# A map of segment marks in a graph kernel: 2048 positions per row instead of 512 groups of four

## The diff under test

The layout of the map changes. A row now holds 2048 consecutive positions, four groups of 512, and 98 of the 128 rows are used (2048 x 98 = 200,704). So the marks of a group lie in one row, 512 columns wide, in the order of positions.

- `count`: row and column of a mark are now `position >> 11` and `position & 2047`, five instructions (one addition, two integer operations and two copies) where there were seven.
- `send`: the column numbers, the column one-hot and the map are 2048 wide. VectorE makes the one-hot in four instructions of 512 columns where there was one of 1568. Each of TensorE's four products has 512 columns where it had 392, and so have the zeros and the evictions.
- `max`: the copy on GpSimd and the semaphore `s_mark` are gone. TensorE does the four transposes and then one product of 512 columns for all the marks: column r of the identity, broadcast, is the weight (it picks row r of the map), and the map's columns of this group are what moves.

```diff
+MROW = 2048
...
-        marki = ph.sb("marki", [P, 5, NBLK], I32)
+        marki = ph.sb("marki", [P, 3, NBLK], I32)
...
-            v.tensor_scalar(marki[:, 1, :], marki[:, 0, :], 2, None, ALU.logical_shift_right).then_inc(s_mark, 1)
-            v.tensor_scalar(marki[:, 2, :], marki[:, 0, :], 9, None, ALU.logical_shift_right).then_inc(s_mark, 1)
-            v.tensor_scalar(marki[:, 3, :], marki[:, 0, :], 3, None, ALU.bitwise_and).then_inc(s_mark, 1)
-            v.wait_ge(s_mark, 4)
-            v.tensor_scalar(marki[:, 4, :], marki[:, 1, :], P - 1, None, ALU.bitwise_and).then_inc(s_mark, 1)
-            v.scalar_tensor_tensor(S.mark_c[:, 0:NBLK], marki[:, 2, :], float(G), marki[:, 3, :], ALU.mult, ALU.add)
-            v.wait_ge(s_mark, 5)
-            v.tensor_copy(S.mark_p[:, 0:NBLK], marki[:, 4, :])
+            v.tensor_scalar(marki[:, 1, :], marki[:, 0, :], 11, None, ALU.logical_shift_right).then_inc(s_mark, 1)
+            v.tensor_scalar(marki[:, 2, :], marki[:, 0, :], MROW - 1, None, ALU.bitwise_and).then_inc(s_mark, 1)
+            v.wait_ge(s_mark, 3)
+            v.tensor_copy(S.mark_p[:, 0:NBLK], marki[:, 1, :])
+            v.tensor_copy(S.mark_c[:, 0:NBLK], marki[:, 2, :])
...
-        MW = TE // MQ
+        MW = MROW // MQ
...
-        col = ph.sb("col", [P, TE])
+        col = ph.sb("col", [P, MROW])
...
-        hotc = ph.sbs("hotc", 2, [P, TE], BF16)
+        hotc = ph.sbs("hotc", 2, [P, MROW], BF16)
...
-            pool.iota(col[:], pattern=[[1, TE]], base=0, channel_multiplier=0,
+            pool.iota(col[:], pattern=[[1, MROW]], base=0, channel_multiplier=0,
...
-                    v.tensor_scalar(hotc[h][:], col[:], S.mark_c[:, m], None, ALU.is_equal).then_inc(s_hot[h], 1)
+                    for q in range(MQ):
+                        w = slice(q * MW, (q + 1) * MW)
+                        last = v.tensor_scalar(hotc[h][:, w], col[:, w], S.mark_c[:, m], None, ALU.is_equal)
+                    last.then_inc(s_hot[h], 1)
...
-        mark = ph.sbs("mark", NB, [P, W], BF16)
...
-                if s == 0:
-                    wait(pool, s_x[b], r)
-                    pool.tensor_copy(mark[b][:], S.marks[:, bass.ds(g * W, W)]).then_inc(s_mark[b], 1)
-                    return
...
-            runs(GT, [0, 3], NB, pool, step)
+            runs(GT, [3], NB, pool, step)
...
-                    pe.wait_ge(s_mark[b], r + 1)
...
-                        c = slice(k, W * P, W)
-                        pe.transpose(ps_x[b % 2][:, c], row[b][:, k, :], S.ident[:])
-                        last = pe.matmul(ps_k[b % 2][:, c], mark[b][:, k:k + 1].to_broadcast([P, P]), S.ident_b[:],
-                                         start=True, stop=True)
-                    last.then_inc(s_x[b], 1)
+                        pe.transpose(ps_x[b % 2][:, k:W * P:W], row[b][:, k, :], S.ident[:])
+                    pe.matmul(ps_k[b % 2][:, :], S.ident_b[:, bass.ds(r, 1)].to_broadcast([P, P]),
+                              S.marks[:, b * W * P:(b + 1) * W * P], start=True, stop=True).then_inc(s_x[b], 1)
```

More of the change, by code:

```diff
@@ L781, in max_phase @@
         ps_o = [ph.bank(f"ps_o{k}") for k in range(2)]
-        s_row, s_mark, s_x, s_down, s_run, s_o, s_back, s_out = (
-            ph.sems(n) for n in ("s_row", "s_mark", "s_x", "s_down", "s_run", "s_o", "s_back", "s_out"))
+        s_row, s_x, s_down, s_run, s_o, s_back, s_out = (
+            ph.sems(n) for n in ("s_row", "s_x", "s_down", "s_run", "s_o", "s_back", "s_out"))
         s_z = ph.sem("s_z")
@@ L2300, in program @@
         with ExitStack() as c2:
-            S.marks = sb(c2, "marks", [P, TE], BF16)
+            S.marks = sb(c2, "marks", [P, MROW], BF16)
             send_phase(nc, S, a)
```

## The computation

```
gathered = H[dst]                                  # 200000 x 128
agg = segment_max(gathered, src, num_segments=N)   # maximum over the edges of each source node
H_neigh = where(deg[:, None] > 0, agg, 0.0)
H_concat = concatenate([H, H_neigh], axis=1)
return H_concat @ W.T + b
```

## The kernel as it stood

| | |
|---|---|
| profiled execution, own time | 13491.28 us |
| its span | 13489.7 us |
| median of three runs | 13495.78 us |
| busy: TensorE, its weight loads | 9118.6, 7335.8 us |
| busy: VectorE, ScalarE, GpSimd | 8174.9, 4331.8, 9126.6 us |
| scatters of `send`, first to last start | 2853.9 to 5038.0 us |
| scans of `max`, first to last start | 5053.5 to 5789.1 us |

### Its profile

The page is one execution under the profiler, slowest core; times in us unless marked ns, Lnnn a source line. Parts: engine busy times, 40 slices in busy tenths (PEclk is TensorE's granted clock), DMA queues, the critical chain, the costliest instruction groups (busy, mean ns, idle before and its releaser), DMA issues. The chain is left out here.

```text
span 13489.7 us, 226628 instructions
## 1 busy us (share of the span) xinstructions
PE 9118.6 (68%) x54949; PEld 7335.8 (54%) x54950; DVE 8174.9 (61%) x20048; ACT 4331.8 (32%) x13907; POOL 9126.6 (68%) x9951
## 2 busy tenths in 40 slices
PE   4466666655555558879999999877777776444444
PEld 2255555544444437768888888554545465333333
DVE  6677777744444436657777777477777744333334
ACT  6633223211111115543333333455555532000002
POOL 9977777777777773356666666177777713777775
PEclk9987777765555559999999999999999977555555
DMA  5023333322222228857777777322222221122224
GB/s 194 0 41 49 49 49 50 49 60 75 74 74 74 73 63 277 279 172 198 197 197 197 197 196 189 66 56 56 56 56 56 56 25 53 52 53 53 52 53 57
DMA packets 2004093, 1307.44 MB, mean 97 GB/s; under 512 B 1477267, under 2 KB 1755599, under 8 KB 2003970
## 3 DMA queue, kind: packets, MB, share of 16 engines
q1 hardware_dynamic: 1679682, 604.85, 19.3%
q0 software_dynamic: 324288, 701.18, 19.0%
HBM read 939.12 MB, written 372.83 MB: 97 GB/s over the span
## 5 line engine op out<-in xcount | busy, mean ns | idle before, releaser
L1125 POOL DMA_INDIRECT edge_fs<-tab_a,edge_ix x1664 | 1575.7, 947 | 957.7 <-DVE edge_ix L1220 633.8
L2070 POOL DMA_INDIRECT edge_ys<-tab,edge_ix x1664 | 1579.9, 949 | 903.9 <-issue 506.8
L657 POOL DMA_INDIRECT by_src<-send_row,send_pl x1664 | 1678.5, 1009 | 515.6 <-issue 506.5
L1616 POOL DMA_INDIRECT edge_sv<-tab,edge_ix x1664 | 1592.5, 957 | 572.8 <-issue 427.5
L480 POOL DMA_INDIRECT records<-place_pl,place_place x1568 | 1606.6, 1025 | 516.7 <-issue 476.7
L2114 PE MATMUL edge_psA<-edge_ys,edge_oh 128*128 128x128 f32 x3328 | 861.2, 440 | 1259.1 <-DMA edge_ys<-tab,edge_ix 1238.5
L2114 PEld LDWEIGHTS edge_psA<-edge_ys,edge_oh 128*128 128x128 f32 x3328 | 740.8, 328 | 1379.5 <-issue 1128.1
L1731 PE MATMUL edge_psA<-edge_oh,edge_m 128*128 128x128 f32 x6656 | 951.3, 302 | 580.5 <-DVE edge_m L1712 580.2
L1731 PEld LDWEIGHTS edge_psA<-edge_oh,edge_m 128*128 128x128 f32 x6656 | 870.7, 211 | 651.2 <-DVE agg L1671 623.0
L2103 DVE TENSOR_TENSOR agg<-agg,edge_psA 128x128 f32 x1664 | 476.9, 287 | 1233.8 <-PE edge_psA L2114 1232.5
L1268 PE MATMUL edge_psH<-edge_fd,edge_ohT 128*128 128x256 f32 x3328 | 1021.6, 389 | 27.1 <-issue 19.7
(11 more groups left out here) (345 smaller groups left out, 24233.5 us busy)
## 6 DMA issues: line engine op xcount, KB each, us to landing
edge_fd<-tab_b SPq DMA_DIRECT2D x1664, 128.0 KB
max_row<-by_src SPq DMA_DIRECT2D x392, 256.0 KB, 3.9
running<-max_back POOLq DMA_DIRECT2D x392, 256.0 KB
records<-count_tmpl SPq DMA_DIRECT2D x64, 858.0 KB, 20.1
send_pl<-records SPq DMA_DIRECT2D x416, 132.0 KB, 2.4
edge_pl<-records SPq DMA_DIRECT2D x832, 50.0 KB
place_pl<-in_edge_attr SPq DMA_DIRECT2D x390, 100.0 KB
by_src<-send_row,send_pl POOLq DMA_INDIRECT x1664, 2.2
```

Of the source, the lines that this page charges most:

```text
L657: pool.indirect_dma_start(S.by_src[:], bass.IndirectOffsetOnAxis(ap=at, axis=0), row[b][:, k, :], None, bounds_check=bound, oob_is_err=Fal ...
L1125: pool.indirect_dma_start(rows[b % len(rows)][:, k, :], None, table[:], bass.IndirectOffsetOnAxis(ap=ix[b][:, k:k + 1], axis=0)).then_inc( ...
L1616: pool.indirect_dma_start(sv[b % NSV][:, k, :], None, S.tab_2[:], bass.IndirectOffsetOnAxis(ap=ix[b % NSV][:, k:k + 1], axis=0)).then_inc( ...
L2070: pool.indirect_dma_start(ys[b][:, k, :], None, table, bass.IndirectOffsetOnAxis(ap=ix[b][:, k:k + 1], axis=0)).then_inc(s_got[b], 16)
```

## Expected

Send was taken as bound by GpSimd's 1664 scatters, max by a scan, ScalarE and TensorE chain of 3.68 us per two groups. 13491.3 - 45 (send) - 33 (max) = 13413 us profiled, 13418 as median; range 13380 to 13475.

## Timing with the edit

The kernel now needs 0.84% less time.

The changed kernel takes 13377.34 us (median of four runs, 13372.99 to 13388.75), where the kernel before took 13492.13 (four runs beside it). The ratio is 0.9916, interval 0.9899 to 0.9933.

What follows compares the result with a forecast made beforehand.

Steps and rivals of the forecast that it cites:

- a late one: Send: scatter whose second need also meets the compare; forecast to end at 1.42 us instead of 1.88, 96 of them.
- rows of another phase: Place: trace rows where a scatter ends 0.86 us after one vector instruction although others follow; taken to hold for the pieces.
- Rivals 1 and 4: Send: lock never let go between pieces, +70 us, chance 0.12; second need waits for last piece, 0 us, chance 0.08.
- the prediction's own two needs: Send: a scatter needs the port about 0.12 us after its start and again 0.72 us later.
- the wait for the copy: Max: TensorE's wait for GpSimd's copy of the marks; its removal saves 0.03 us in two groups.
- GpSimd's copy itself: Max: GpSimd's copying of the marks, once off the loop, was to bring nothing beyond the wait.
- 196 x 3.68: Max: 3.68 us for two groups in two interleaved chains, 196 times, gives 721 of the window's 738 us.
- the middle, 0.135: Max: assumed us per transpose step, between 0.11 and 0.15; four steps take 0.54 us, 0.25 less than before.
- The product of 512 columns: Max: the single product of marks takes 0.377 us against 0.27, adding 0.11 us in two groups.
- Rivals 2 and 3: Max: no gain (DMA bound or transposes no faster), 13446, chance 0.17; TensorE clock falls, +235 us, chance 0.02.
- The load: Max: rows land in 3.9 us, four groups take 7.0 and the section about 1, leaving some 1.7 us.
- the best corner of the sum: Max: largest gain within the bounds, 53 us, at 0.11 us a transpose step; used for the range's lower end.

Runs made afterwards that it cites:

- e1: Kernel before with only send's long compare cut into four pieces of 392 columns: 13461.17 us, ratio 0.9964.
- e2: Changed kernel with send's compare of 2048 columns in one instruction instead of four: 13473.49 us, ratio 0.9974.
- e9: Kernel before without GpSimd's copy in max; the four products take the map's own column as weights: 13472.23 us, ratio 0.9984.
- e3: Changed kernel with GpSimd's copy and TensorE's wait for it put back in max, copied values unused: 13406.6 us, ratio 0.9928.
- e10: Changed kernel with four marks products alternating with the transposes, each writing every fourth column, without GpSimd's copy: 13428.16 us, ratio 0.9953.
- c1: The changed kernel run again, unaltered, for a second profile: 13382.36 us, ratio 0.9915.
- e6: Changed kernel with the next group's product of marks before the write-back of the group before, with its own semaphore: 13281.31 us, ratio 0.9841.

## Afterwards

### Why the prediction was wrong

**Send: right.** 45 us were forecast and 48 measured; the mean scatter is 980 ns (982 forecast), a late one ends at 1.39 us (1.42). That the port is let go between two pieces, read from rows of another phase, is shown by e1 and e2. Rivals 1 and 4 are out: the scatters end before the last piece does. Some of it was luck, because the earlier trace rows carried less than was read from them. By the prediction's own two needs the second fell at 1708.14 (1707.42 + 0.72), inside the L500 that ends at 1708.39, and the scatter ended at 1708.28 all the same. So it is in 285 of 291 lengthened scatters of place. The instructions of place held off the first need only, as rival 1 suspected, and the rows said nothing of the second.

**Max: the right direction, 33 us forecast and 64 measured.** Two steps of it failed.

The first: "So the wait for the copy is worth 0.03 us in two groups", and "GpSimd's copy itself, off the loop then, is worth nothing more". In the steady turn it was worth that. But I priced the edge from a turn in which all went well. Four times in max GpSimd is some 2.7 us late of itself, and through the copy behind the write this reached TensorE, about 4 us each with the slower clock after it. The copy was worth 19.4 (e9) to 21.0 us (e3) and not 6: 13 to 15 of the 31 us that are missing. The sum of the prediction showed the hole: 196 x 3.68 is 721 of 738 us, and the 17 that were over were not asked for.

The second is a term that was mis-sized: "Rows are still written to every fourth column, so I take the middle, 0.135". The step between transposes is 0.109, the low end of my bounds. Four steps of 0.135 instead of 0.109 to 0.115 are some 16 us, the other half of what is missing. What had made a pair slow came with the products of marks, which wrote to every fourth column (e10), and the prediction had charged it to the transposes. The removal of the gaps is worth 36.7 us, and four products made one only 5.5. The product of 512 columns, 0.38 us, and the handover were as forecast; the turn came out at 3.44 where 3.51 stood, within its bounds of 3.41 to 3.57.

Rivals 2 and 3 did not come: there is no wait for rows, and the clock stayed at 0.99. The load had more to spare than the prediction says, 7.0 - 3.9 - 1 = 2.1 us by its own terms and not 1.7; nothing hung on it. With the steady loop inside its bounds and the stalls missed, even the best corner of the sum (53 us in max) fell 11 short, and with it the range. The 3 us by which the median lies below the range are within what runs differ by: the same kernel took 13382.36 in c1, inside it. The 31 us in max are not.

### What to carry to other kernels

When a loop's period times its count doesn't give the phase, look for what the rest is before the sum is made: a rare pause of a helper engine costs nothing until something on the path queues behind it, or waits for the buffer that it frees. A long VectorE instruction that holds GpSimd off can be cut into pieces where it stands; for pieces of 0.4 us and longer, where the two needs of the other engine fall between the cuts told here how much comes back. Try a product that writes its bank without gaps before you count products.

### What the runs showed of the hardware

- The 114th, 224th and 334th of GpSimd's 392 plain writes of 256 KB begin 2.7 us late in every kernel of this study, at intervals of 206 us in the kernel before and of 162 in e6. So it goes by the number of writes and not by time; the cause is open.
- After such a stall, with TensorE idle for 2.5 us, its granted clock was 0.50 for 3.4 us (5482.1 to 5485.5 in the kernel before), and products that went at 0.22 us a pair went at 0.43.
- A scatter of 0.97 us is held off by a compare at two moments, about 0.12 and 0.85 us after its start. With the compare in 1, 2, 4 and 8 pieces the delay was 88, 32, 15 and 6 us; with eight, single pieces took up to 583 ns instead of 345. The `tensor_tensor` instructions of place held off the first of the two only.
- A bf16 product of 128 columns, alternating with transposes, costs 0.05 us more when it writes every fourth column than when it writes them in a row; f32 transposes in a row lose nothing by it. Why is open.
- The DMA engines moved 303 GB/s at a share of 0.91 and 351 at 0.99.
